# Transposing row maxima by DMA through memory, and probabilities times V for two score tiles in a row

### Which function is being tuned?

```python
q, k, v = split(x @ w_qkv);  q = q / sqrt(32)
scores = where(causal, einsum('bqhd,bkhd->bhqk', q, k), -1e10)
attn = softmax(scores, axis=-1)
x = layernorm(x + einsum('bhqk,bkhd->bqhd', attn, v) @ w_out)
h = fwht(silu(gate(fwht(x * SU_ug))) * up(...) * SU_dp)
x = layernorm(x + (h @ W_down.T) * Wscale_dp)
```

### What does the change do?

A head's maxima are no longer transposed on TensorE. VectorE's last reduction writes 128x4 values, and a DMA stores them to a scratch tensor in memory in query order (512 elements of 4 bytes, not contiguous); a second DMA reads that row back into the Q stack once the first has landed. In the loop SyncE issues the store at the tile of the head's last row product and the load one tile later, and its other work for that tile, such as storing a finished pair's outputs, stands between the two. The 16 turns leave the list of items: 24 row products now stand among the V projections (21 with 4 turns before), and 1.75 items go with a score tile (2.25 before). Probabilities times V runs at odd tiles only, for the tiles four and three behind, one after the other; the last three tiles come after the loop as before. The layout of the maxima in their small tile changes so that one reduction takes the two parts of each group.

```diff
--- before.py
+++ after.py
@@ -56,10 +56,10 @@
 
 
 ROWS = (
-    (((0, 0, 0, 256), (256, 2, 512, 256)), ((0, 0, 256, True), (6, 256, 256, True))),
-    (((0, 1, 0, 512),), ((1, 0, 512, True),)),
+    (((0, 0, 0, 256), (256, 2, 512, 256)), ((0, 0, 256, True), (5, 256, 256, True))),
+    (((0, 1, 0, 512),), ((2, 0, 512, True),)),
     (((0, 2, 0, 512),), ((4, 0, 512, False),)),
-    (((0, 3, 0, 512),), ((5, 0, 512, False),)),
+    (((0, 3, 0, 512),), ((6, 0, 512, False),)),
     (((0, 3, 512, 512),), ((7, 0, 512, True),)),
 )
 NR = len(ROWS)
@@ -73,22 +73,25 @@
     for h in range(H):
         for r in range(NR):
             items.append(("row", h, r))
-            if r == 0 and h > 0:
-                items.append(("turn", h - 1, 0))
             if (h, r) in ((12, 1), (15, 3)):
                 items.append(("inverse", (h - 12) // 3, 0))
-    return items + [("turn", H - 1, 0), ("inverse", 2, 0), ("inverse", 3, 0)]
+    return items + [("inverse", 2, 0), ("inverse", 3, 0)]
 
 
 ITEMS = row_items()
 AT = {item: n for n, item in enumerate(ITEMS)}
-BEFORE = AT[("turn", PAIRS - 1, 0)] + 1
 ROWS_PER_JOB = 4
+BEFORE = 6 * ROWS_PER_JOB
 LOOPED = AT[("inverse", 2, 0)]
 
 
 def items_end(g):
-    return min(LOOPED, BEFORE + 9 * (g + 1) // 4)
+    return min(LOOPED, BEFORE + 7 * (g + 1) // 4)
+
+
+def times_v_at(g):
+
+    return [t for t in (g - LAG - 1, g - LAG) if t >= 0] if g % 2 else []
 
 
 def items_of(g):
@@ -174,7 +177,8 @@
         diagonal = sb("diagonal_mask", [P, G], BF16)
         had = [sb(f"hadamard{s}", [P, P], F32R) for s in range(2)]
         select = sb("select", [KT, P], F32)
-        neg = [sb(f"neg_max{s}", [P, 8], F32) for s in range(2)]
+        neg = [sb(f"neg_max{s}", [P, TT, 2], F32) for s in range(2)]
+        neg_cols = [sb(f"neg_cols{s}", [P, TT], F32R) for s in range(4)]
         su_ug = sb("su_ug", [P, KT], F32)
         su_dp = sb("su_dp", [P, FT], F32)
         ws = sb("ws_ug", [P, 2 * FT], F32)
@@ -226,7 +230,6 @@
         wo = [at(f"wo{s}", STACKS + s * 2048, [KT, D], F32R) for s in range(2)]
         row_mask = at("row_mask", XR + 22528, [BANK])
 
-        neg_row = [at(f"neg_row{s}", XR + 16384 + s * P, [P], F32R, TT) for s in range(4)]
         masked_rows = {r: at(f"masked_rows{r}", XR + 23040 + n * BANK, [BANK]) for n, r in enumerate(MASKED_ROWS)}
         sum_cols = [at(f"sum_cols{s}", XR + 26112 + s * 16, [QN * KT // P]) for s in range(2)]
 
@@ -268,9 +271,10 @@
         q_staged = [sem(f"q_staged{m}") for m in range(KT)]
         k_staged = [None, None] + [sem(f"k_staged{m}") for m in range(2, KT)]
         qk_ld = [sem(f"qk_ld{s}") for s in range(PAIRS)]
+        max_st = [sem(f"max_st{s}") for s in range(4)]
         max_ld = [sem(f"max_ld{s}") for s in range(4)]
         rows_full, rows_read = sem("rows_full"), sem("rows_read")
-        neg_done = sem("neg_done")
+        neg_set, neg_done = sem("neg_set"), sem("neg_done")
         s_full, exp_done = sem("scores_full"), sem("exp_done")
         v_done = sem("v_copied")
         pv_done, o_read = sem("pv_done"), sem("o_read")
@@ -380,11 +384,19 @@
                                      words(stage_k[m][first:first + DH, (0, 1, 0)[row], :, :, :]
                                            ).rearrange("r b o g -> r (b o g)")).then_inc(qk_ld[pair], 16)
 
+                def store_max(h):
+
+                    sp.wait_ge(neg_done, h + 1)
+                    sp.dma_start(io["max_rows"][h].rearrange("(t p) -> p t", t=TT), words(neg_cols[h % 4][:, :]),
+                                 allow_slow_non_contiguous=True).then_inc(max_st[h % 4], 16)
+
                 def load_max(h):
 
-                    sp.wait_ge(rows_read, AT[("turn", h, 0)] + 1)
+                    sp.wait_ge(max_st[h % 4], 16 * (h // 4 + 1))
+                    if h >= 4:
+                        sp.wait_ge(s_full, PER_PAIR * (h // 2 - 2) + 1)
                     sp.dma_start(words(qs[h // 4 % 2][3 * DH:3 * DH + 1, h % 4, :]),
-                                 words(neg_row[h % 4][:, :])).then_inc(max_ld[h % 4], 16)
+                                 io["max_rows"][h:h + 1, :]).then_inc(max_ld[h % 4], 16)
 
                 def store_o(pair):
 
@@ -429,10 +441,13 @@
                     sp.dma_start(k_dram[:, m * P:(m + 1) * P, :].rearrange("c p n -> p c n"),
                                  words(stage_k[m]).rearrange("p c b o g -> p c (b o g)")).then_inc(k_staged[m], 16)
                 for h in range(PAIRS):
-                    load_max(h)
+                    store_max(h)
+                    if h > 0:
+                        load_max(h - 1)
                     if h == 2:
                         for i in range(2):
                             sp.dma_start(wd_raw[i], io["wd"][i]).then_inc(wd_ld[i], 16)
+                load_max(PAIRS - 1)
                 staged_wait(sp, q_staged[2:] + k_staged[2:])
                 sp.wait_ge(bf_done, BUTTERFLY)
                 sp.dma_start(wd_raw[3], io["wd"][3]).then_inc(wd_ld[3], 16)
@@ -447,7 +462,9 @@
 
                 for g in range(NT + LAG + 2):
                     for h in range(H):
-                        if h >= PAIRS and tile_of(("turn", h, 0)) == g:
+                        if h >= PAIRS and tile_of(("row", h, NR - 1)) == g:
+                            store_max(h)
+                        if h >= PAIRS and tile_of(("row", h, NR - 1)) + 1 == g:
                             load_max(h)
                     for pair in range(H // 2):
                         if last_tile(2 * pair + 1) + LAG + 1 == g:
@@ -700,6 +717,8 @@
             def _(dve):
                 nc.vector.memset(warm[:, :], 0.0).then_inc(warm_done, 1)
                 nc.vector.memset(eps[:, :], EPS).then_inc(scales_done, 1)
+                for s in range(2):
+                    nc.vector.memset(neg[s][:, 0:2, 1], -MASKED).then_inc(neg_set, 1)
 
                 def job_low(n):
                     dve.wait_ge(pj_hi, n + 1)
@@ -749,15 +768,10 @@
                         nc.vector.tensor_tensor(o_half[h % 2], o_half[h % 2], b, ALU.mult).then_inc(rows_read, 1)
                         return
                     dve.wait_ge(rows_full, n + 1)
-                    if kind == "turn":
-                        if h >= 4:
-                            dve.wait_ge(max_ld[h % 4], 16 * (h // 4))
-                        nc.vector.tensor_copy(neg_row[h % 4][:, :], b[0:TT, 0:P]).then_inc(rows_read, 1)
-                        return
                     if r in MASKED_ROWS and h >= 1:
                         dve.wait_ge(rows_read, AT[("row", h - 1, r)] + 1)
                     for result, col, w, masked in ROWS[r][1]:
-                        out = neg[h % 2][:, result:result + 1]
+                        out = neg[h % 2][:, result // 2, result % 2:result % 2 + 1]
                         if masked:
 
                             mm = nc.vector.tensor_tensor_reduce(
@@ -768,11 +782,13 @@
                     mm.then_inc(rows_read, 1)
                     if r == NR - 1:
                         dve.wait_ge(rows_read, n + 1)
-                        nc.vector.tensor_reduce(neg[h % 2][:, 2:4],
-                                                neg[h % 2][:, 4:8].rearrange("p (half t) -> p t half", half=2),
-                                                AX.X, ALU.min).then_inc(neg_done, 1)
+                        if h >= 4:
+                            dve.wait_ge(max_st[h % 4], 16 * (h // 4))
+                        nc.vector.tensor_reduce(neg_cols[h % 4][:, :], neg[h % 2][:, :, :], AX.X, ALU.min
+                                                ).then_inc(neg_done, 1)
 
                 done = 0
+                dve.wait_ge(neg_set, 2)
                 for n in range(4, NJ - NB):
                     job_low(n)
                 while done < BEFORE:
@@ -911,10 +927,7 @@
                     out = bank(ROW_BANKS[n % 2])
                     if n >= 2:
                         pe.wait_ge(rows_read, n - 1)
-                    if kind == "turn":
-                        pe.wait_ge(neg_done, h + 1)
-                        mm = nc.tensor.transpose(out[0:TT, 0:P], neg[h % 2][:, 0:TT], eye_f[:, :])
-                    elif kind == "inverse":
+                    if kind == "inverse":
                         pe.wait_ge(inverse_ld[h % 2], 16 * (h // 2 + 1))
                         mm = nc.tensor.matmul(out, select[:, :], sums[h % 2], start=True, stop=True)
                     else:
@@ -1009,8 +1022,8 @@
                     scores(g)
                     for n in todo[1:]:
                         row_item(n)
-                    if g >= LAG:
-                        times_v(g - LAG)
+                    for t in times_v_at(g):
+                        times_v(t)
                 row_item(AT[("inverse", 2, 0)])
                 for g in range(NT - LAG, NT):
                     times_v(g)
@@ -1147,7 +1160,7 @@
     "ws_ug": [P, 2 * FT], "ws_dp": [D], "masks": [P, P + G + 2 * P], "eye": [P, P], "select": [KT, P],
 }
 
```

(2 more changed lines are left out.)

### Where does the old version spend its time?

The page is one execution under the profiler, slowest core; times in us unless marked ns, Lnnn a source line. Parts: engine busy times, 40 slices in busy tenths (PEclk is TensorE's granted clock), DMA queues, the critical chain, the costliest instruction groups (busy, mean ns, idle before and its releaser), DMA issues.

```text
span 332.2 us, 4357 instructions; the slowest of 8 cores (327.8 to 332.2 us)
## 1 busy us (share of the span) xinstructions
PE 319.8 (96%) x1609; PEld 234.7 (71%) x1609; DVE 146.1 (44%) x340; ACT 140.1 (42%) x209; POOL 175.2 (53%) x88
## 2 busy tenths in 40 slices
PE   8799999999999999999997999999999999999993
PEld 3588888866555555555665788888888888888882
DVE  0553616778666757662347323332411041322265
ACT  2234622115445536558737564655532333222210
POOL 4516299928999999990220357877725250000000
PEclk9799999999999999999999999999999999999998
DMA  5979998959726661041340022231132400000002
GB/s 45 217 231 280 355 220 209 312 188 332 171 44 136 146 150 25 12 135 29 142 136 2 0 64 65 69 120 65 63 122 67 126 2 0 2 0 0 1 34 95
DMA packets 14541, 36.64 MB, mean 110 GB/s; under 512 B 3812, under 2 KB 4152, under 8 KB 13496
## 3 DMA queue, kind: packets, MB, share of 16 engines
q1 hardware_dynamic: 14520, 36.36, 38.7%
HBM read 26.80 MB, written 5.24 MB: 96 GB/s over the span
## 4 chain that ended last, share of the span: by engine, by line
PE 87%; DVE 5%; DMA 4%; ACT 1%; issue 1%; SPq 1%; DVEq 0%
PE psum L1096 26%; PE psum L1105 11%; PE psum L1000 10%; PE psum L928 8%; PE psum L895 7%; PE psum L957 7%; PE psum L982 6%; PE psum L954 3%; DMA raw<-in_wqkv 3%; PE psum L1063 2%; PE psum L1082 2%; PE psum L919 1%; PE psum L986 1%; DVE masked_rows L763 1%; PE psum L1021 1%
## 5 line engine op out<-in xcount | busy, mean ns | idle before, releaser
L1096 PE MATMUL psum<-xt,wug_part 128*128 128x512 f32 x384 | 88.7, 390 | 0.1
L1096 PEld LDWEIGHTS psum<-xt,wug_part 128*128 128x128 f32 x384 | 72.0, 188 | 15.6 <-issue 0.5
L531 POOL TENSOR_TENSOR wug_part<-wug_raw,wug_part 128x1024 fp32r<-128x1024 f32 x16 | 38.4, 2401 | 50.7 <-ACT wug_part L603 50.7
L610 ACT ACTIVATE probs<-psum 128x1024 f32<-128x1024 f32 (+1 forms) x40 | 37.4, 939 | 38.3 <-PE psum L986 38.1
L763 DVE CUSTOM_DVE_ANT_0 masked_rows<-psum,row_mask 128x256 f32<-128x256 f32 (+1 forms) x64 | 34.4, 557 | 22.7 <-PE psum L928 22.1
L1105 PE MATMUL psum<-wd_hi,h_part 128*128 128x512 f32 x128 | 39.6, 389 | 0.0
L1000 PE MATMUL psum<-probs,v_all 128*33 128x512 f32 (+7 forms) x256 | 38.5, 413 | 0.0
L858 DVE SCALAR_TENSOR_TENSOR hidden<-psum,ws_ug,silu 128x512 f32<-128x512 f32 x16 | 12.0, 751 | 58.4 <-PE psum L1096 58.4
L928 PE MATMUL psum<-k_stacks,q_stacks 96*128 96x512 f32 (+1 forms) x96 | 36.4, 414 | 1.0 <-DVE neg_max L763 1.0
L515 POOL TENSOR_TENSOR spare<-wd_raw 128x1024 f32<-128x1024 f32 x12 | 28.2, 2371 | 0.5
L515 POOL TENSOR_TENSOR wd_raw<-spare 128x1024 f32<-128x1024 f32 x12 | 28.2, 2368 | 0.4
(11 more groups left out here) (103 smaller groups left out, 419.2 us busy)
## 6 DMA issues: line engine op xcount, KB each, us to landing
wug_raw<-in_wug SPq DMA_DIRECT2D x16, 512.0 KB, 3.4
wd_raw<-in_wd SPq DMA_DIRECT2D x4, 1024.0 KB, 8.5
q_stacks<-q_parts SPq DMA_DIRECT2D x24, 128.0 KB, 3.4
k_stacks<-stage_k SPq DMA_DIRECT2D x24, 128.0 KB, 3.4
k_stacks<-k_parts SPq DMA_DIRECT2D x12, 256.0 KB, 5.2
raw<-in_wqkv SPq DMA_DIRECT2D x8, 256.0 KB, 8.6
q_parts<-stage_q SPq DMA_DIRECT2D x4, 512.0 KB, 8.7
k_parts<-stage_k SPq DMA_DIRECT2D x2, 1024.0 KB, 6.0
```

The lines of the kernel that those rows point to most:

```text
L531: nc.gpsimd.tensor_tensor(wug[f % 3][1], wug_raw[f % 2], words(wug[f % 3][0]), ALU.subtract).then_inc(wug_done, 1)
L610: nc.scalar.activation(probs[g % NP][:, 0:n], bank(2 * (g % 2), n), ACT.Exp, scale=SCALE).then_inc(exp_done, 1)
L1096: mm = nc.tensor.matmul(bank(banks[f % 2]), wug[f % 3][wp][:, which, k, :], xt[xp][:, k, :], start=x == 0, stop=x == 11)
```

### What were the times without the change?

| what | value |
|---|---|
| time, median of 2 runs | 345.17 us (334.74 to 355.6) |
| profiled execution: its own time, span of its slowest core | 334.1 us, 332.2 us |
| TensorE matmul busy over the span | 319.8 us (96%) |
| the same, 90 to 150 us (the loop over score tiles) | 59.36 of 60 us |
| VectorE busy, 90 to 150 us | 38.9 of 60 us |
| ScalarE busy, 90 to 150 us | 32.1 of 60 us |
| chain that ended last: share of TensorE | 87% |
| granted TensorE clock, 55 to 200 us | 1.00 |
| DMA of a head's sums out of o_out, issue to landing, median | 1.7 us |

### What was expected?

TensorE was taken to bound the score-tile loop, busy 59.36 of 60 us. From 334.1 us, less 4.8 saved (turns 2.5, joins 2.3), plus a 4.5 us wait at tile 35: 334 us, range 329 to 341.

### Did it help?

Change in run time: +57.4%.

| | before | after |
|---|---|---|
| time, median | 352.53 us (333.64 to 355.6, 10 runs) | 527.9 us (520.4 to 533.18, 11 runs) |
| ratio after to before | | 1.574, 95% interval 1.563 to 1.586 |
| profiled execution: span of the slowest core | 332.2 us | 533.2 us |
| TensorE matmul busy | 319.8 us | 349.2 us |
| TensorE not busy (span less busy) | 12.4 us | 184.0 us |

The account below looks back on a forecast made before the run.

Parts of the forecast that it names:

- the price of the store: SyncE's DMA of a head's maxima to memory: lands in 1.7 us, like the DMA of the sums.
- the strongest way to slower: Store several us over 1.7: tile 35 waits 9 us, first tiles held 3 us, 342 us; slower by over 2%: 0.11.
- slack: Score-tile loop: most heads have three tiles or more between load and use of their maxima; the last head does not.
- The wait that was forecast: TensorE at tile 35, last head: load issued some 6 us after the row product, landed at 7.7; about 4.5 us lost.
- The gain that was forecast: Probabilities times V on TensorE: eighteen joins, at 0.13 us for each group, save 2.3 us.
- waits of row products for their banks: Row products on TensorE: whatever they then wait for banks comes off the 4.8 us gain; no size given.
- The 2.5 us for the turns: 16 turns removed from TensorE: 4.3 us busy, 0.7 us idle before them, part overlapping neighbours; 2.5 us saved.
- waits as waits only: Score-tile loop: a wait that TensorE meets counts nearly one for one, like its work, at full granted clock.

### Why was the prediction wrong?

**The main cause.** The kernel went to 527.9 us median, 1.574 times the time before, because the new store of a head's maxima writes 512 separate words of 4 bytes side by side into memory, and such a store takes 17.9 us median to land on the slowest core. SyncE waits for each landing, 16 times over, and what its program has behind that wait goes out late; TensorE, which had waited for little, then waits for the maxima and for the K of later heads: 184.0 us of its span without work, 12.4 before. With the same bytes, order and waits but the words written contiguously, 16 bytes from each partition and so without the reordering, the store landed in 4.1 us and the kernel took 363.17 us, ratio 1.085. So 85% of the loss, (57.4 - 8.5) / 57.4, hung on the shape of one 2 KB store. With the words still separate but 512 or 64 bytes apart the store landed in 5.0 and 5.3 us: what costs is separate words side by side in memory, not pieces of 4 bytes as such. Straight into SBUF 128 such words, side by side in a row, landed in 2.2 us.

**The step that failed: the price of the store.** The prediction took 1.7 us for it, from a DMA of the same 2 KB in the profile before. That DMA moves the sums from SBUF to SBUF in runs of 16 words; nothing in the profile before writes single words to memory, and so no row there bore the price. The prediction did name a slower store as the strongest way to slower, but sized it at several microseconds, for 342 us in all. The store measured 17.9 us, ten times the 1.7 us.

The Trainium skill, page "DMA: Bandwidth & Descriptors", section "Specifications", says that transfers under 512 bytes fall below line rate, since the DMA engine then reads, modifies and writes. The runs agree only in part: pieces of 4 bytes landed in 5.0 us when apart and in 17.9 us when adjacent, both far below that size, so size alone does not set the cost here. The same page of the Trainium skill, section "Anatomy of one DMA — SWDGE (gpsimd) path", puts most of a DMA's fixed cost of about 2 us, for a DMA issued from GpSimd, into the wait until the memory confirms the write. The DMAs here go out from SyncE, and their trace agrees only in that the time is waiting: over 14.5 us of such a store the DMA engines were busy for 2%. That it is this wait, and why it is many times 2 us, no run shows.

**The step that failed with it: slack.** The prediction held that most heads have three tiles or more between the load of their maximum and its use, so that only the last head would wait. At 17.9 us a landing that slack was gone, and the first scores of six pairs waited 96.7 us. And it looked at the maximum alone: SyncE issues in order, and what stood behind the stores were, among others, the Q and K loads of later pairs; TensorE waited 63.7 us for late K. Even with the contiguous store, 15.2 us of waits for late K remained on the slowest core, and 13.8 us before scores. Issuing the loads of heads 4 to 12 later, on top of that, left one wait for late K of 3.7 to 7.5 us on each core; on the one looked at, SyncE was held before those loads by two stores that had gone out behind 2 MB of weights. No run issued the store from a queue with nothing else behind it, so how much a free SyncE alone would save stays open.

**The wait that was forecast.** A wait of about 4.5 us was expected at tile 35, for the last head, from SyncE's order of issues. With the contiguous store, where the landing of 4.1 us comes nearest to the assumed one, it was 4.78 us on the slowest core (4.7 to 6.2 over the eight), and by the path that was forecast: four output stores stood between the store and the load, and the load went out 6.2 us after the start of the last row product, against 6 us assumed. So this step held, once the store was fast. In the kernel after the wait was 23.38 us, one of many, as the load waited for the store's landing.

**The gain that was forecast.** Joining probabilities times V was to save 2.3 us. With that part alone the ratio was 1.001 (0.997 to 1.005). The saving in busy time is there, 36.5 us for all of probabilities times V against 38.5, but in that kernel's profile TensorE's waits for VectorE's work on the maxima and for probabilities rose by about 2 us on every core. The prediction allowed for waits of row products for their banks, but put no number on them. The 2.5 us for the turns were not measured by themselves.

**The clock.** The prediction counted waits as waits only. In the kernel after, the granted clock stood at 0.50 of full speed (1.2 of 2.4 GHz) while TensorE was idle and averaged 0.51 to 0.80 over the stretches of 10 us and more between the waits in which it was busy nearly throughout, against 1.00 over the same part of the kernel before; TensorE's busy time rose from 319.8 to 349.2 us for less work. About 29 us of the 201 us between the spans are this.

### What carries over to other kernels?

A transposing store to memory is priced by its pieces and where they fall, not by its bytes: find a row of the same kind, element size and target, before using its time, and if there is none, widen the range on that side. Let the store write what lies contiguous, or space out the words, and then look at what the queue that waits for it has still to issue. A DMA that an in-order issuer waits for delays everything behind it, so its slack is that of the most urgent issue behind it. And a wait that reaches TensorE can cost a stretch at the lower clock on top: with the contiguous store six of TensorE's seven waits in the loop did.

### What did the runs show of the hardware?

- 512 words of 4 bytes to adjacent addresses in memory: 17.9 us median to landing on the slowest core (12.2 to 31.9; medians of 15.5 to 21.1 over the eight cores). The same words 64 bytes apart: 5.3 us; 512 bytes apart: 5.0 us; as 128 runs of 16 bytes, contiguous: 4.1 us. All eight cores did this at once. How the memory orders such writes no run here shows.
- A load of 1 MB that was issued just before such a store landed after 16.8 to 22.4 us over the eight cores, after 4.8 to 6.0 us in the kernel before and 4.8 to 6.2 us with the store contiguous or its words apart: such a store seems to delay a large transfer next to it too.
- Reading 512 separate words back from memory, 512 bytes apart, took 3.8 us to land: reads of single words were not slow.
